# One product for queries and keys, fewer and reordered loads, and reordered stage changes in an audio tower kernel

## The edit

Keys and queries come from one matmul with a joined weight; keys land on partitions of their own and ScalarE copies them in two halves into a zeroed tile. The taps are laid out in the input array, so that a half group is loaded by one DMA in place of three. The weights of the second convolution are loaded by themselves, and the experts' weights after all input. TensorE's and VectorE's first and last rounds of the tokenizer are written out in a new order. Several norms at stage changes take the inverse root by Ln and Exp and one refinement step in place of Sqrt and reciprocal. Left-over work of one stage, and early work of the next, is placed in other rounds. The diff is cut; among what is left out are like moves in the other engines' lists.

```diff
     def load_half(eng, g, b, r, some=slice(0, H2), sem=None):
-        for k in range(3):
-            lo = r * H2 + k + some.start
-            rows = m.x[bass.ds(g * GS, GS), :, lo:lo + some.stop - some.start].rearrange("s c l -> (s c) l")
-            a = 64 * r + 16 * k
-            eng.dma_start(x_in[b][a:a + 16, some], rows).then_inc(sem or x_sem[b], 16)
+        lo = r * H2 + some.start
+        eng.dma_start(x_in[b][64 * r:64 * r + K1, some],
+                      m.x[bass.ds(g * K1, K1), lo:lo + some.stop - some.start]).then_inc(sem or x_sem[b], 16)
...
         load_first(eng, 0)
-        eng.wait_ge(x_first, 96)
-        m.load_rest(eng)
+        eng.wait_ge(x_first, 32)
+        m.load_w2(eng)
         for r in range(2):
             load_half(eng, 1, 1, r)
+        m.load_rest(eng)
+        load(2, 0)
+        load(3, 1)
         m.load_layers(eng)
...
-            for n, w in enumerate(("wk", "wq")):
-                eng.matmul(m.ps[:, 2 + n, :], col(m, w), x2[b][:, :], start=True, stop=True).then_inc(kq_ps.sem, 1)
+            eng.matmul(m.ps[:, kq_bank(g), :], col(m, "wqk"), x2[b][:, :], start=True, stop=True).then_inc(kq_ps.sem, 1)
...
         def first():
             for h in range(4):
                 conv1(0, 0, h)
+            conv1(1, 1, 0)
+            eng.wait_ge(conv1_max.sem, conv1_max.at(0, 2))
+            eng.matmul(m.ps[:, 2, :], m.warm[:, 0:P], m.warm[:, :], start=True, stop=True)
+            conv1(1, 1, 1)
             eng.wait_ge(w2_sb, 1)
-            eng.wait_ge(padded, 6)
+            eng.wait_ge(padded, 7)
+            conv2(0, 0)
+            conv1(1, 1, 2)
+            conv1(1, 1, 3)
             eng.wait_ge(m.cstb_sem, 16)
-            conv2(0, 0)
-            conv1(1, 1, 0)
-            conv1(1, 1, 1)
-            conv1(1, 1, 2)
             keys_queries(0, 0)
-            conv1(1, 1, 3)
             values(0, 0)
...
+        def tail():
+            conv1(NG - 1, 1, 3)
+            conv3(NG - 4)
+            weights(0)
+            weights(1)
+            conv2(NG - 1, 1)
+            turn(NG - 3)
+            weights(2)
+            keys_queries(NG - 2, 0)
+            values(NG - 2, 0)
+            weights(3)
...
-                eng.wait_ge(kq_ps.sem, kq_ps.at(g, n + 1))
-                nc.scalar.activation(to[:, :], m.ps[:, 2 + n, :], ACT.Identity,
-                                     bias=col(m, bias)).then_inc(kq_sb.sem, 1)
+            eng.wait_ge(kq_ps.sem, kq_ps.at(g))
+            bank = kq_bank(g)
+            for rows in HALVES:
+                to, at = slice(rows.start, rows.start + 32), slice(rows.start + 32, rows.stop)
+                nc.scalar.activation(k_sb[to, :], m.ps[at, bank, :], ACT.Identity,
+                                     bias=col(m, "bk", at)).then_inc(kq_sb.sem, 1)
+            nc.scalar.activation(q_sb[:, :], m.ps[:, bank, :], ACT.Identity, bias=col(m, "bq")).then_inc(kq_sb.sem, 1)
...
+            nc.scalar.activation(log[:, sl], var[:, sl], ACT.Ln, bias=m.eps[:, :]).then_inc(log_sb, 1)
...
+            nc.scalar.activation(dev[:, sl], log[:, sl], ACT.Exp, scale=-0.5).then_inc(std_sb, 1)
...
+        def refine(eng, sl, first, v, shift, to, count):
+
+            eng.scalar_tensor_tensor(out=diff[:, sl], in0=first[:, sl], scalar=-0.5, in1=first[:, sl],
+                                     op0=ALU.mult, op1=ALU.mult).then_inc(root_sb, 1)
...
-        after["round"] = lambda: m.parts["n5"][2](eng, 1)
-
-        def last_round():
-            m.parts["n6"][0](eng, 0)
-            m.early["e1_sel"](eng)
+        after["second", 1] = lambda: m.parts["n5"][2](eng, 1)
+        after["second", 3] = lambda: m.early["e1_sel"](eng)
...
-PHASES = [(tokenizer, 0), (norm("n1", 4 * TS, twice=True), 0), (attention0, 56576), (norm("n2", 4 * TS), 0), (mlp0, 0),
-          (norm("n3", 4 * TS), 0), (experts0, 67712), (norm("n5", 4 * TS), 0), (attention1, 0), (norm("n6", 4 * TS), 0),
+PHASES = [(tokenizer, 0), (norm("n1", 4 * TS, twice=True, logs=(0, 1)), 0), (attention0, 56576), (norm("n2", 4 * TS, logs=(0,)), 0), (mlp0, 0),
+          (norm("n3", 4 * TS), 0), (experts0, 67712), (norm("n5", 4 * TS, logs=(1,)), 0), (attention1, 0), (norm("n6", 4 * TS, logs=(0, 1)), 0),
           (experts1, 67712)]
```

More of the change, by code:

```diff
@@ L45 @@
 TOK_A = sum(w for _, w in COLS)
-COLS += [("ident", P), ("w2", 3 * P), ("wq", P), ("wk", P), ("wv", P), ("w3", 4 * P)]
+COLS += [("w2", 3 * P)]
+TOK_B = sum(w for _, w in COLS)
+COLS += [("ident", P), ("wqk", P), ("wv", P), ("w3", 4 * P)]
 TOK_END = sum(w for _, w in COLS)
@@ L171, in tokenizer, with steps @@
     m.attended = (x3_sb.sem, x3_sb.at(NG - 1))
-    def steps(eng, first, rest):
+    def steps(eng, first, rest, tail):
         first()
@@ L179, in steps, with known, pair, kq_bank @@
             rest(2 * i + 1, 1)
[L180 to L185, removed]
-    def load_half(eng, g, b, r, some=slice(0, H2), sem=None):
-        for k in range(3):
-            lo = r * H2 + k + some.start
-            rows = m.x[bass.ds(g * GS, GS), :, lo:lo + some.stop - some.start].rearrange("s c l -> (s c) l")
-            a = 64 * r + 16 * k
-            eng.dma_start(x_in[b][a:a + 16, some], rows).then_inc(sem or x_sem[b], 16)
+        tail()
+    def known(g, least):
+        return not isinstance(g, int) or g >= least
+    def pair(g, h):
+        return 0 if not isinstance(g, int) or g > 1 else 2 * h if g == 0 else 6 * (h % 2)
+    def kq_bank(g):
+        return 5 if isinstance(g, int) and g == NG - 1 else 2
+    def load_half(eng, g, b, r, some=slice(0, H2), sem=None):
+        lo = r * H2 + some.start
+        eng.dma_start(x_in[b][64 * r:64 * r + K1, some],
+                      m.x[bass.ds(g * K1, K1), lo:lo + some.stop - some.start]).then_inc(sem or x_sem[b], 16)
     def load_first(eng, r):
@@ L370, in rest @@
         def rest(g, b):
[L371 to L385, removed]
@@ L403, in rest @@
[L403 to L406, removed]
+            conv1(g + 1, 1 - b, 3)
+            if known(g, 2):
+                conv3(g - 2)
+            conv1(g + 2, b, 0)
+            conv2(g + 1, 1 - b)
+            turn(g - 1)
+            conv1(g + 2, b, 1)
+            keys_queries(g, b)
+            values(g, b)
+            conv1(g + 2, b, 2)
+            attend(g - 1, 1 - b)
+            energy(g, b)
+        def tail():
[9 more added lines that the diff above has]
+            weights(3)
+            attend(NG - 3, 1)
+            energy(NG - 2, 0)
+            conv3(NG - 3)
+            keys_queries(NG - 1, 1)
+            values(NG - 1, 1)
+            eng.wait_ge(m.a1_weights_sb, 2)
+            m.early["a0_biases"](eng)
+            turn(NG - 2)
+            energy(NG - 1, 1)
+            attend(NG - 2, 0)
+            conv3(NG - 2)
+            turn(NG - 1)
+            attend(NG - 1, 1)
+            m.early["a0_turn"](eng)
+            conv3(NG - 1)
@@ L411, in pe @@
         eng.wait_ge(prep, 1)
-        steps(eng, first, rest)
+        steps(eng, first, rest, tail)
     def dve(eng):
@@ L447, in reduce1 @@
         def reduce1(g, b, h):
-            pair = 2 * h if isinstance(g, int) and g == 0 else 0
+            bank = pair(g, h)
             eng.wait_ge(conv1_ps.sem, conv1_ps.at(g, h + 1))
@@ L501, in first, with tail @@
             reduce1(2, 0, 0)
+            maxima(0)
             reduce1(2, 0, 1)
-            maxima(0)
             reduce2(1, 0)
+            reduce2(1, 1)
             reduce1(2, 0, 2)
-            reduce2(1, 1)
         def rest(g, b):
[L509 to L516, removed]
-                count(g - 2)
[L518 to L537, removed]
+            reduce1(g + 1, 1 - b, 3)
+            reduce1(g + 2, b, 0)
+            soften(g - 1)
+            reduce2(g + 1, 0)
+            reduce2(g + 1, 1)
+            reduce1(g + 2, b, 1)
+            if known(g, 2):
+                count(g - 2)
+            reduce1(g + 2, b, 2)
+            add(g - 1, 1 - b)
+            maxima(g)
+        def tail():
+            reduce1(NG - 1, 1, 3)
+            soften(NG - 3)
+            reduce2(NG - 1, 0)
+            reduce2(NG - 1, 1)
+            count(NG - 4)
+            add(NG - 3, 1)
+            maxima(NG - 2)
+            soften(NG - 2)
+            m.early["a0_scaled"](eng)
+            maxima(NG - 1)
+            add(NG - 2, 0)
+            count(NG - 3)
+            m.parts["n1"][0](eng, 0)
+            soften(NG - 1)
+            m.parts["n1"][2](eng, 0)
+            m.early["a0_biases_sb"](eng)
+            count(NG - 2)
+            add(NG - 1, 1)
         def last():
@@ L605, in rest, with tail @@
         def rest(g, b):
[L606 to L612, removed]
-                last(g - 2)
-            if among(g, 1, NG):
-                exps(g - 1, range(7, 8))
-            if not among(g, 0, NG - 1) and among(g, 0, NG):
-                m.parts["n1"][1](eng, 0)
-            if among(g):
-                pooled(g, b)
-            if not among(g, 0, NG):
-                m.early["a0_act"](eng)
-                scaled()
```

(56 more changed lines are left out.)

293 lines of the change are left out of this document (174 added, 119 removed).

## The computation

```python
def tokenizer(x):                                # (64, 8192)
    h = stack([x[:, :4096], x[:, 4096:]], 1)     # (64, 2, 4096)
    h = maxpool(relu(bn(conv1d(h, w1, b1, stride=1, pad=1))), 8)   # (64, 16, 512)
    h = maxpool(relu(bn(conv1d(h, w2, b2, stride=1, pad=1))), 4)   # (64, 64, 128)
    q, k, v = Wq @ h + bq, Wk @ h + bk, Wv @ h + bv                # 8, 8, 64 channels
    h = gamma * (v @ softmax(q.T @ k).T) + h
    return bn(conv1d(h, w3, b3, stride=2, pad=1))                  # (64, 128, 64)

h = tokenizer(x)
h = h + attn0(layernorm(h))     # local and linear attention, MLP
h = h + experts0(layernorm(h))  # 16 experts, top 2, with a norm of its own
h = h + attn1(layernorm(h))     # 8 heads of 64 channels
h = h + experts1(layernorm(h))  # 32 small experts
```

## Where the time went without the edit

| | before |
|---|---|
| median of 3 runs | 989.29 us |
| profiled execution | 982.16 us |
| its span | 980.4 us |
| PE busy | 924.4 us (94%) |
| DVE busy | 702.7 us (72%) |
| ACT busy | 642.8 us (66%) |
| POOL busy | 518.7 us (53%) |
| mean granted TensorE clock | 0.977 |

### Profiler output for the unedited kernel

How to read it: one execution, slowest core, us unless ns; L and a number is a source line. 1 busy time by engine, 2 the same in 40 slices (tenths; PEclk the granted TensorE clock), 3 DMA queues, 4 the chain that set the end, 5 groups by cost and what they waited for, 6 DMA issues and landing times. The chain is left out here.

```text
span 980.4 us, 35512 instructions
## 1 busy us (share of the span) xinstructions
PE 924.4 (94%) x12674; PEld 670.1 (68%) x12674; DVE 702.7 (72%) x1964; ACT 642.8 (66%) x1205; POOL 518.7 (53%) x814
## 2 busy tenths in 40 slices
PE   7899988999798999999999997899999999969998
PEld 2355556777566888888888884566666666658887
DVE  4577745777666577877878778788888888875553
ACT  1245556888666677877878775777777777754444
POOL 0001015888684578787887875455555656452110
PEclk8899998999999999999999998999999999999999
DMA  8624000000000000000000000000000000000001
GB/s 281 110 34 64 0 2 1 2 0 0 2 1 1 3 3 3 0 0 0 0 0 0 1 3 1 1 3 0 0 0 0 0 0 0 1 2 18 21 21 28
DMA packets 10961, 14.89 MB, mean 15 GB/s; under 512 B 9392, under 2 KB 9520, under 8 KB 9968
## 3 DMA queue, kind: packets, MB, share of 16 engines
q1 hardware_dynamic: 10704, 13.63, 6.1%
q10 hardware_dynamic: 192, 0.39, 0.2%
HBM read 11.92 MB, written 2.10 MB: 14 GB/s over the span
## 5 line engine op out<-in xcount | busy, mean ns | idle before, releaser
L1807 ACT ACTIVATE e_hid<-ps,cst 128x512 f32<-128x512 f32 x256 | 155.1, 687 | 53.7 <-PE ps L1579 53.7
L1514 POOL TENSOR_TENSOR e_acc<-e_acc,e_part 128x512 f32<-128x512 f32 x96 | 122.2, 1273 | 34.1 <-DVE e_part L1735 27.1
L1591 PEld LDWEIGHTS ps<-ew,e_hid 128*64 128x64 f32 x4096 | 124.8, 138 | 21.9 <-issue 10.4
L1591 PE MATMUL ps<-ew,e_hid 128*64 128x64 f32 x4096 | 133.8, 224 | 0.0
L1579 PE MATMUL ps<-e_xs,ew 64*128 64x256 f32 x1024 | 129.7, 393 | 0.0
L1735 DVE TENSOR_TENSOR e_part<-ps,e_wt 128x512 f32<-128x512 f32 x128 | 86.8, 687 | 44.5 <-PE ps L1591 39.6
L1579 PEld LDWEIGHTS ps<-e_xs,ew 64*128 64x128 f32 x1024 | 94.6, 189 | 15.7 <-issue 2.7
L2004 POOL TENSOR_TENSOR a_sum<-a_part 128x256 f32<-128x256 f32 x64 | 46.5, 727 | 94.0 <-DVE a_part L2112 93.9
L2073 PEld LDWEIGHTS ps<-cst,a_ex 128*128 128x128 f32 x512 | 56.6, 143 | 50.7 <-issue 50.7
L2101 DVE TENSOR_REDUCE a_rmax<-ps 128x8 f32<-128x1024 f32 x64 | 78.1, 1221 | 14.9 <-PE ps L2065 13.0
L226 POOL TENSOR_TENSOR t_prob<-t_ex,t_rscale 128x512 f32<-128x512 f32 x8 | 11.9, 1491 | 133.2 <-DVE t_rscale L477 133.2
(11 more groups left out here) (258 smaller groups left out, 1994.0 us busy)
## 6 DMA issues: line engine op xcount, KB each, us to landing
x_in<-x_dram SPq DMA_DIRECT2D x42, 128.0 KB, 4.8
cst<-cst_dram SPq DMA_DIRECT2D x1, 3101.0 KB, 13.0
out_dram<-e_res SPq DMA_DIRECT2D x16, 128.0 KB, 2.0
ew<-ew_dram SPq DMA_DIRECT2D x1, 1024.0 KB, 15.1
cst<-cst_dram SPq DMA_DIRECT2D x1, 704.0 KB, 5.1
ew<-ew_dram SPq DMA_DIRECT2D x1, 512.0 KB, 16.9
x_in<-x_dram ACTq DMA_DIRECT2D x6, 64.0 KB, 3.7
x_in<-x_dram SPq DMA_DIRECT2D x6, 64.0 KB, 3.8
```

Of the source, the lines that this page charges most:

```text
L1514: eng.tensor_tensor(acc[:, :, :, :], acc[:, :, :, :], part[n % RING][:, :, :, :], ALU.add).then_inc(sum_sb.sem, 1)
L1591: mm = eng.matmul(m.ps[rows, 6 + n % 2, to:to + C], hid[e % 8][:, a:a + C], w2[:, e * C:e * C + C], start=True, stop=True)
L1807: nc.scalar.activation(hid[e % 8][:, :].rearrange("p (r t) -> p r t", r=2), m.ps[:, 4 - 2 * (n % 2):6 - 2 * (n % 2), j * 256:(j + 1) * 256 ...
```

## A guess before measuring

TensorE was taken to set the pace almost everywhere. Gains of 7 us (joined product), 8 us (start) and 4, 3 and 2 us (seams) sum to 24 us, giving 966 us, range 952 to 981.

## Measured

New time over old: 0.9846, so faster.

The changed kernel takes 972.0 us (median of 4 runs, 971.5 to 976.5) against 988.6 us before (986.2 to 990.4): a ratio of 0.9846, with a 95% interval of 0.9818 to 0.9875. It is 16.6 us faster by the medians and 15.2 by the ratio.

The account below looks back on a forecast made before the run.

Parts of the forecast that it names:

- Step 1: Tokenizer's steady rounds: one product for queries and keys saves about 0.95 us in each of eight groups, 7 us in all.
- the strongest way to slower: Tokenizer: ScalarE's chain replaces TensorE as the pace, and seams get new waits; about 994 us, chance of slower 0.04.
- Step 2: Kernel start: two conv1 products and a warm product fill TensorE's 3.13 us wait and banks are spread; 8 us gained.
- Step 3: Stage changes: reordering and log/exp roots regain about 4 us behind the tokenizer, 3 us around 600 us, 2 us at others.
- the other seams: Stage changes besides those behind the tokenizer and around 600 us, such as around 270 us: 2 us regained.

## Review

### Why the forecast of faster was right, and where its steps were wrong

The forecast was 966 us by a sum of 24 us; 16.6 us came by the medians, 15.2 by the ratio. The side was right, the sum too large, and two of its steps were wrong. That the time lies in the stated range is in part luck: one term of 8 us came to little or nothing, and the range was wide enough for that.

**The main cause of the gain** is the tokenizer's round, which went from 15.78 to 14.59 us in the mean, and most of this needs the joined product and the new order together. It is the largest part that a run ties down, 5.2 of the 16.6 us: with the product issued twice in the new kernel it took 977.2 us, 5.2 us more, at a round of 15.45 us; with the joined product in the old order the round was 16.33 us. Two more parts were undone alone. With the inverse root of the last samples put back ahead of the second attention's second group the kernel took 975.6 us, 3.6 more, of which 2.1 are seen in that stage (TensorE's wait there 2.12 us in place of 0.85). With Sqrt in place of log and exp everywhere it took 975.4 us, 3.4 more (TensorE's wait in the first attention's second group 5.85 us in place of 3.39); but that is their worth in the new order, where Sqrt needs two table loads more than it did in the kernel before. The intervals of the last two overlap that of the change, so their waits are shown and their sizes are rough, and the three do not add up to the gain.

**Step 1, the product: near in size, wrong in its reason.** The forecast took 0.95 us of TensorE's time in each of eight groups, 7 us, nearly all on the path, and said that the extra key copy falls into a wait that ScalarE has anyway. In the new order 0.86 us per round came, 5.2 us in all. Put into the old kernel alone, the joined product made it slower, 992.2 us against 986.5: the three copies take 2.1 us in a row, the energy waited 0.79 us for the last, and the round grew to 16.33 us. What hides the copies is the new order, which puts values and an attention product ahead of the energy. An idle ScalarE says nothing on whether somebody waits for the copy; the strongest way to slower that was named, the chain through ScalarE, is what happens without the reordering.

**Step 2, the start: wrong.** The forecast took 8 us from filling the hole ahead of the first conv2. The first turn of probabilities came 41.4 us behind the first product, where before it was 41.6 in one profile and 44.2 in another. The conv1 product put into the hole needs the second group's input, which was not there (2.49 us of waiting on the load), the clock fell as before, and three products at half speed then stood ahead of conv2, which started 5.9 us later than before. With conv2 moved back to the front, and the first joined product two conv1 products ahead, the kernel took 967.0 us, 5 us less than the change; two further kernels with that order and one more edit each took 966.7 and 966.2. So the forecast of about 966 us was reached by the kernel without this part. What the fewer and reordered loads are worth was not tested by itself.

**Step 3, the seams: half right.** 4 us were forecast behind the tokenizer, 1.7 us came by the profiles (20.8 to 19.0 us); 3 us at the start of the second attention, 3.3 to 4.2 us came over all of it, about half by the place of one inverse root, the rest not tied to one move. Moving left-over sums off the first row maximum, the part of that seam which looks best in the trace (the first exponential comes 3.0 us earlier behind the stage's first product), gave no more than 0.5 us of that stage: with them put back the kernel took 972.7 us. The forecast 2 us at the other seams did not come: the first attention, the MLP and what leads to the experts took 138.5 us before and 139.0 after. A wait of TensorE there stayed at 1.98 us, and behind it the clock fell (a product of 1.13 us took 2.08) where in both profiles of before it had not.

**The baseline.** 6 us of the gain by the medians are not in the pair of profiles, since the profiled execution of before was the quickest seen. Its rows were a fair picture of what waits for what, but not of how long the stretches at the lower clock are.

**The table loads.** That log and exp need no table change between them while Sqrt does is what the Trainium skill says (ScalarE: Activation LUTs, Table sets: the hidden batching unit); the trace agrees, with a load of 1.28 us for each change of table and none at the first attention's norm in the changed kernel. The same page of the Trainium skill gives about 1.38 us more for draining at each load (What ACT_TABLE_LOAD costs); the traces do not show it, the next activation starting right behind the load (in the kernel before, a load at 618.47 us and the Sqrt at 619.76).

### What to carry to other kernels

Before an operation is taken from the pacing engine, follow what its result needs next: if the saved time reappears as a wait for the copies of that result, independent work has to be moved between the two. Here the product alone cost 0.55 us a round, the order with two products gained 0.33, and both together gained 1.2. Before work is put into a hole, look when its input lands; a product that itself waits for a load delays what stood behind the hole. A gain at one point in a trace is not yet a gain in time: the left-over sums that were moved behind the first row maximum gave 2.7 us there and 0.4 three maxima later, since the engine still had to do them.

### What the runs showed of the hardware

- The place where TensorE falls to the lower of its two clock levels (1.2 GHz, a granted clock of 0.5) is not fixed by the program. In two profiles of the unchanged kernel before, the same conv1 product behind a wait of 1.33 and 1.32 us took 1.13 us in one and 2.08 in the other. After a wait of 3.13 us the first conv2 took 5.50 us in three profiles and 2.86 in two; in these two the opening warm products had taken 5.57 and 5.63 us, in the three others 6.11 to 6.59, so the clock had risen earlier. Executions of the unchanged kernel ran from 982.2 to 990.5 us at mean clocks of 0.977 to 0.969. The Trainium skill (TensorE: Matmul & The Clock Gate, What's actually happening) says that the monitor runs freely of the kernel and that the transition varies; the traces agree that it varies, and no run here shows why.
- Warm products in the waits keep the clock up where they stand, and neither run that only added them could be told from its partner (966.7 against 967.0 us, 971.5 against 972.0). At the end of the tokenizer the energy still started at 138.34 us, when the copy on ScalarE allowed it, and the stretch behind the tokenizer got longer (21.2 us in place of 19.0); for the start the cause stays open.
- A copy on ScalarE of 32 partitions by 512 takes as long as one of 128 partitions by 512 (1.38 us for two against 0.69 for one), so splitting a copy by partitions doubles its cost.
